# Moving the z statistics, a silu burst and one product between engines in a fused scan and expert kernel

**Profiler page.** How to read it: one execution, slowest core, us unless ns; L and a number is a source line. 1 busy time by engine, 2 the same in 40 slices (tenths; PEclk the granted TensorE clock), 3 DMA queues, 4 the chain that set the end, 5 groups by cost and what they waited for, 6 DMA issues and landing times.

```text
span 192.6 us, 2779 instructions
## 1 busy us (share of the span) xinstructions
PE 159.1 (83%) x904; PEld 133.3 (69%) x904; DVE 151.8 (79%) x300; ACT 118.6 (62%) x241; POOL 133.3 (69%) x127
## 2 busy tenths in 40 slices
PE   7689959497607986997589889987896999989994
PEld 7658856376407965886478668866775888778883
DVE  0589994997999799899978889999699897364411
ACT  3359479989695548955855597594739942361320
POOL 1164798499996999994999999999999730200000
PEclk9999999855965799999999999999999999999999
DMA  5912999289865004410502560000010000010000
GB/s 156 310 44 104 367 442 412 110 334 429 339 219 216 3 0 204 187 49 17 201 0 80 196 218 0 2 2 3 0 54 0 3 0 0 0 54 0 3 22 32
DMA packets 6797, 23.18 MB, mean 120 GB/s; under 512 B 1144, under 2 KB 4096, under 8 KB 4736
## 3 DMA queue, kind: packets, MB, share of 16 engines
q1 hardware_dynamic: 5168, 21.69, 29.1%
q10 hardware_dynamic: 1616, 1.33, 2.2%
HBM read 21.84 MB, written 1.18 MB: 119 GB/s over the span
## 4 chain that ended last, share of the span: by engine, by line
PE 34%; DVE 28%; ACT 16%; POOL 10%; issue 8%; DMA 3%; DVEq 0%; SPq 0%; POOLq 0%
PE wb L1074 7%; PE yb L958 6%; POOL dbu L356 4%; DVE hps L670 4%; POOL ch L366 4%; PE wb L1013 4%; ACT dab L481 4%; DVE conv_h L670 3%; PE wb L1015 3%; PE wb L1014 3%; DVE raw_gs L807 3%; DVE ch L702 3%; DMA conv_h<-in_conv_w_t 3%; DVE dab L680 3%; ACT L582 2%
## 5 line engine op out<-in xcount | busy, mean ns | idle before, releaser
L356 POOL TENSOR_TENSOR dbu<-du,b_rows 128x512 f32<-128x512 f32 x62 | 78.0, 1280 | 2.6 <-DMA b_rows<-bc_hbm 2.3
L481 ACT ACTIVATE dab<-delta,a_neg 128x255 f32<-128x255 f32 x96 | 41.0, 464 | 27.8 <-DVE conv_h L670 15.9
L958 PE MATMUL yb<-consts_sb,ch 128*128 128x128 f32 x256 | 39.9, 293 | 5.7 <-DVE ch L702 4.5
L958 PEld LDWEIGHTS yb<-consts_sb,ch 128*128 128x128 f32 x256 | 33.0, 151 | 12.5 <-DVE ch L702 5.7
L366 POOL TENSOR_TENSOR ch<-conv_h,c_rows 128x512 f32<-128x512 f32 x25 | 32.1, 1283 | 5.3 <-PE yb L958 2.9
L670 DVE TENSOR_TENSOR_SCAN conv_h<-dab,dbu 128x512 f32<-128x512 f32 x25 | 29.8, 1205 | 0.0
L670 DVE TENSOR_TENSOR_SCAN hps<-dab,dbu 128x512 f32<-128x512 f32 x23 | 28.1, 1223 | 1.8 <-ACT dab L481 0.5
L1013 PE MATMUL wb<-whi,ctx_hi 128*128 128x512 f32 x56 | 24.1, 430 | 4.1 <-ACT raw_gs L534 3.4
L1074 PE MATMUL wb<-down_sb,raw_gs 128*128 128x256 f32 x112 | 26.3, 380 | 0.3 <-DVE raw_gs L807 0.3
L1074 PEld LDWEIGHTS wb<-down_sb,raw_gs 128*128 128x128 f32 x112 | 20.3, 190 | 2.8 <-DVE raw_gs L807 0.5
L1015 PE MATMUL wb<-whi,ctx_lo 128*128 128x512 f32 x56 | 22.0, 393 | 0.0
(11 more groups left out here) (150 smaller groups left out, 267.3 us busy)
## 6 DMA issues: line engine op xcount, KB each, us to landing
b_rows<-bc_hbm SPq DMA_DIRECT2D x7, 1024.0 KB, 5.0
c_rows<-bc_hbm SPq DMA_DIRECT2D x7, 1024.0 KB, 4.7
raw_gs<-in_w_gate_up SPq DMA_DIRECT2D x1, 2048.0 KB, 12.7
x_sb<-in_x ACTq DMA_DIRECT2D x1, 1024.0 KB, 8.4
down_sb<-in_w_down SPq DMA_DIRECT2D x1, 1024.0 KB, 16.5
out<-x_sb SPq DMA_DIRECT2D x3, 256.0 KB, 2.1
conv_h<-in_conv_w_t SPq DMA_DIRECT2D x1, 512.0 KB, 5.4
b_rows<-bc_hbm SPq DMA_DIRECT2D x1, 512.0 KB, 7.1
```

Of the source, the lines that this page charges most:

```text
L356: gp.tensor_tensor(halves(dbu[:, g % RING, :]), du[:, b % 2, :, :], row_of(b_rows, b, n), ALU.mult)\
L481: last = act.activation(dst[:, c, 1:L], delta[:, b, c, 1:L], ACT.Exp, scale=a_neg[:, c, n:n + 1])
L958: return pe.matmul(yb[:, o:o + P], src[:, c, t * P:(t + 1) * P], ident, start=start, stop=stop, is_transpose=True)
```

**Old kernel.**

| what | value |
|---|---|
| time, median of 3 runs (lowest to highest) | 194.28 us (193.98 to 194.47) |
| the profiled execution: its own time, its span | 194.77 us, 192.6 us |
| busy over the span: PE, DVE, ACT, POOL | 83%, 79%, 62%, 69% |
| softplus of batch 0 on ScalarE (L608) | 14.22 to 15.13 us |
| one table load of ScalarE | 1.28 us |
| first scan of batch 0 starts | 18.23 us |
| decay 4 on ScalarE (L464) | 21.28 us, lasting 0.87 us |
| C*h of one state: VectorE, GpSimd | 0.69 us, 1.28 us |
| gating of y (L730) of batches 0, 1, 2 on VectorE | 57.27, 94.19, 129.63 us |

**Reference program.**

```python
z = layernorm(x)                                  # mean and variance per token
u = silu(causal_conv(in_proj(ctx)) + conv_b)      # 4 batches, 256 channels, 256 steps
dt_lo, Bm, Cm = split(x_proj(u))
delta = softplus(dt_proj(dt_lo) + dt_b)
for n in range(16):                               # states, written here one by one
    h[n] = scan(h[n] * exp(delta * A[n]) + (delta * u) * Bm[n])
y = (sum(Cm[n] * h[n] for n in range(16)) + D * u) * silu(z)
x = x + tanh(g_xattn) * y
xn = layernorm(x)
w = top2_renormalised(softmax(xn @ router_w))
x = x + tanh(g_ffn) * sum(w[e] * (silu(xn @ gate[e]) * (xn @ up[e])) @ down[e] for e in range(8))
```

**Change tried.**

`z_sums` (eight aggregations and eight additions) leaves the prologue of VectorE and stands in batch 0 behind the second scan; `z_shift`, which needs GpSimd's result, goes from n = 1 to n = 2. GpSimd's `z_inv_std` goes from ahead of the inputs of states 2 and 3 to a place behind the input of state 4. On ScalarE, silu of the convolution for batches 1 and 2 and silu of z for batch 0 go from n = 2 to the top of n = 0, ahead of decay 4; silu for batch 3 goes to n = 4, between two table loads of its own. TensorE's x_proj of batch 3 goes from n = 2 to n = 5. The high weight halves go one state earlier. C*h of state 4 goes from GpSimd to VectorE in batches 2 and 3.

```diff
--- before.py
+++ after.py
@@ -48,12 +48,12 @@
     ON_DVE = [
         list(range(NS)),
         [1, 2, 3, 5, 6, 8, 9, 10, 12, 14, 15],
-        [1, 8, 9, 10, 14, 15],
-        [1, 8, 9, 10, 14, 15],
+        [1, 4, 8, 9, 10, 14, 15],
+        [1, 4, 8, 9, 10, 14, 15],
     ]
 
 
-    HIGH_AT = {6: (0,), 7: (1,)}
+    HIGH_AT = {5: (0,), 6: (1,)}
 
 
     LOW_AT = [8, 9, 10, 11]
@@ -398,6 +398,8 @@
                 for n in range(NS):
                     if n + LEAD < NS:
                         state_input(b, n + LEAD)
+                        if not ffn and n == 0:
+                            z_inv_std()
                     elif proj:
                         state_input(b + 1, n + LEAD - NS)
                     if ffn and n == 3:
@@ -424,7 +426,6 @@
             gp.wait_ge(ld_consts, 32)
             gp.tensor_tensor(diag_d[:, :, :], ident.unsqueeze(1).to_broadcast([P, EC, P]),
                              dcol.unsqueeze(2).to_broadcast([P, EC, P]), ALU.mult).then_inc(diag_ready, 1)
-            z_inv_std()
             for n in range(FIRST, LEAD):
                 state_input(0, n)
             body(0)
@@ -541,16 +542,20 @@
             def body(b):
                 ffn, proj = b > 0, b + 1 < B
                 for n in range(NS):
+                    if not ffn and n == 0:
+                        act.preload_act_table_set(SILU_SET)
+                        for k in range(1, B - 1):
+                            conv_silu(k)
+                        z_silu(0)
+                        act.preload_act_table_set(EXP_SET)
                     lead = DLEAD if ffn else len(first_banks)
                     if n + lead < NS:
                         decay(b, n + lead)
                     elif proj and n + lead - NS < DA:
                         decay(b + 1, n + lead - NS)
-                    if not ffn and n == 2:
+                    if not ffn and n == 4:
                         act.preload_act_table_set(SILU_SET)
-                        for k in range(1, B):
-                            conv_silu(k)
-                        z_silu(0)
+                        conv_silu(B - 1)
                         act.preload_act_table_set(EXP_SET)
                     if not ffn and n == 8:
                         act.preload_act_table_set(SOFTPLUS_SET)
@@ -835,6 +840,8 @@
                         if n == NS - 1:
                             c_times_h(0, n)
                         if n == 1:
+                            z_sums()
+                        if n == 2:
                             z_shift()
                         if n == 8:
                             for k in range(1, B):
@@ -879,7 +886,6 @@
             z_rows(0, B)
             x_proj_out(0)
             z_rows(B, B * TC)
-            z_sums()
             dve.wait_ge(w_read[0], 2)
             dve.wait_ge(w_read[1], 2)
             dve.tensor_tensor(flat(du[:, 0, :, :]), flat(delta[:, 0, :, :]), flat(u[:, 0, :, :]), ALU.mult).then_inc(du_ready, 1)
@@ -1118,8 +1124,10 @@
                         downs_of(b - 2, 2)
                     if not ffn and n == 2:
                         in_proj_of(3)
-                        for k in range(1, B):
+                        for k in range(1, B - 1):
                             x_proj(k)
+                    if not ffn and n == 5:
+                        x_proj(B - 1)
                     if not ffn and n == 8:
                         for k in range(1, B):
                             dt_proj(k)
```

**Forecast.** The prediction took VectorE's scans, interrupted by ScalarE's table bursts, to bound batch 0. It summed 194.3 + 3.2 (delay at scan 13) - 0.2 (state 4) = 197.3, lowered for slack to 197.0 us, range 195.2 to 198.8.

**After the run.** Run time went up by 1.2%.

| | before | after |
|---|---|---|
| time, median of 4 runs each on one chip (lowest to highest) | 194.38 us (193.98 to 194.69) | 196.66 us (196.34 to 197.09) |
| profiled execution: its time, its span | 194.77, 192.6 us | 197.09, 195.1 us |
| DVE, ACT, POOL busy | 151.8, 118.6, 133.3 us | 153.6, 121.3, 130.4 us |

The ratio after to before is 1.012, with a 95% interval of 1.0092 to 1.0148: 2.3 us slower. ScalarE has one more pair of table loads (2 x 1.28 us), GpSimd two products fewer. All ratios in this document leave out two slow runs, one of 200.09 us with the statistics moved alone and one of 196.14 us with the burst split alone.

The account below looks back on a forecast made before the run.

Parts of the forecast that it names:

- Its mechanism: Batch 0: GpSimd's root waits behind state 4's input for B rows; VectorE and ScalarE wait, making scan 4 4.6 us late.
- Sums out of the prologue save 0.8 us ahead of du: VectorE, batch 0: without the sums (0.64 and 0.58 us), du can start about 0.8 us sooner after softplus.
- The root takes 2.02 us and VectorE stands still for some 2.9: Batch 0: GpSimd's root takes 2.02 us, ending near 26.3; VectorE reaches the shift near 23.4 and waits some 2.9 us.
- the sum gave the shift 0.5 us: VectorE, batch 0: the root ends near 26.3 and scan 3, behind the shift, starts near 26.8.
- scan 4, forecast near 30.0: Batch 0: behind silu of z (1.12 us), table load (1.28) and decay 4 (0.87), scan 4 starts 4.6 us late.
- The new split of ScalarE's silu burst wins back the old wait of 2.4 us at scan 7: Batch 0: splitting removes VectorE's 2.42 us wait for a decay, so scan 7 is late by 4.6 - 2.4 = 2.2 us.
- If the root were ready in time, the removed 2.4 us would count in full and give 191.9 us: Strongest opposite case: root ready before VectorE reaches the shift, only the removed 2.4 us counts, about 191.9 us; faster 0.09.
- The second burst pushes scan 13 back by another 1 us, to 3.2 us late: ScalarE, batch 0: two loads, one silu and the high weights delay decay 12 and the softplus burst by another 1 us.
- The rest runs without gaps and carries the delay to the end: Batches 1 to 3: VectorE runs almost without gaps and carries the 3.2 us delay to the end.
- The sum of 197.3 us: Whole kernel: 194.3 + 3.2 - 0.2 = 197.3; some slack may absorb a little, so 197.0.
- The product of state 4 on VectorE is free: Batches 2 and 3: the product falls into VectorE's 1.62 us wait for the transposed xn, costing nothing.
- That it gives 0.2 us: Batches 2 and 3: the 1.28 us freed on GpSimd shortens VectorE's waits little, perhaps 0.2 us in all.

**Why the prediction was right, and where its steps were off.**

The change made the kernel 2.3 us slower (196.66 us from 194.38); the prediction said 197.0, in a range of 195.2 to 198.8. Its mechanism held; the sizes did so in part by luck, since errors cancelled, as told step by step. States are numbered from 0, and "scan 3" is VectorE's scan of state 3 in batch 0. Some times are counted from the start of the softplus of batch 0, which moved from 13.59 to 15.16 us between the eight profiled executions; none of the changes touches the work ahead of it.

**The main cause is the place of z's inverse root on GpSimd.** (z is the layernorm of x. VectorE makes its sums, GpSimd takes the inverse root of the variance, VectorE makes the shift from it, and ScalarE needs the shift for silu of z.) The root was put behind the input of state 4, which waits for B rows from DRAM, and two engines that work in order then wait for it. In the trace the sums were ready at 21.1 us, the B rows let GpSimd go on at 22.44, and the root ran from 23.68 to 25.33. VectorE stood still 2.51 us ahead of the shift, and ScalarE 4.50 us ahead of silu of z, with decay 4 behind it. Three runs show it. The statistics (sums, root and shift) moved alone took 197.29 us against 194.11 (ratio 1.0104, interval 1.0029 to 1.0179). The whole change with the same root, but with the shift and silu of z placed so late that nobody waits, took 194.40 against 194.11. The whole change with the statistics put back took 194.03 against 194.15. The position behind the B rows is the larger part: with the root one input sooner the time was 195.30 us and scan 3 came 2.5 us sooner. In the trace the rest came over ScalarE, whose silu of z, table load and decay 4 still stood behind the shift: scan 4 was 2.65 us late from the softplus. How much ScalarE's wait would cost alone was not tried; VectorE's is enough by itself, since with the statistics moved alone, and no burst ahead of decay 4, scan 13 came as late as in the whole change.

**Sums out of the prologue save 0.8 us ahead of du: nearly so.** The gap from the end of softplus to du fell from 0.82 to 0.10 us, which is 0.72. It was lost again at the next stop, since the sums now stand between the scans.

**The root takes 2.02 us and VectorE stands still for some 2.9: both too large.** The root took 1.65 us at its new place and the wait was 2.51. That error was made good by one the other way: the sum gave the shift 0.5 us, about what it took before (0.46), and it took 1.24. So scan 3, forecast near 26.8, started at 26.52, and scan 4, forecast near 30.0, at 29.94. That is closer than it should be, because softplus started 0.63 us sooner in the trace after. Counted from softplus, scan 3 came at 12.93 us for 12.6, and scan 4 at 16.35 for 15.8.

**The new split of ScalarE's silu burst wins back the old wait of 2.4 us at scan 7: this held.** That wait is gone, and scan 7 was 2.06 us late for 2.2 forecast. But it is won back from a delay that the same change made. With the statistics moved alone, scan 13 and the gating of y in all four batches come at the same times as in the whole change, within 0.05 us from the softplus. So under the late root the split is worth nothing.

**If the root were ready in time, the removed 2.4 us would count in full and give 191.9 us: neither came.** The root ended 2.5 us after VectorE had got to the shift. With the split alone, where nobody waits for the root, scan 7 came 1.93 us sooner and scan 13 only 1.25, since the wait ahead of scan 13 grew from 1.44 to 2.13 us. The time was 194.41 us, with a shortest run of 192.62.

**The second burst pushes scan 13 back by another 1 us, to 3.2 us late: it was 0.7 us.** Scan 13 was 2.73 us late as the timelines have it, and 3.36 counted from the softplus, which started 0.63 us sooner in the trace after. In the same count scan 7 was 2.69 us late, so the step between them is 0.7 us.

**The rest runs without gaps and carries the delay to the end: not wholly.** Batch 1 took 36.03 us from gating to gating and not 36.92; VectorE's 0.63 us wait for the transposed xn in it is gone. Batch 2 took 36.01 and not 35.44. Both go with TensorE's clock, as told below, and together they brought 2.74 us late down to 2.43. This was not foreseen. The sum of 197.3 us had 0.3 us taken off for slack, for which no row stood; from the softplus gating of batch 3 was 3.06 us late, and the medians differ by 2.3.

**The product of state 4 on VectorE is free: as far as shown, yes. That it gives 0.2 us: not shown.** Alone it took 194.13 us against 194.11, with an interval of 0.9 us of gain to 0.6 us of loss, and the wait into which it falls shrank from 1.62 to 1.03 us.

**What to carry to other kernels.**

When a small step of a chain is moved to another engine's queue, ask what the instruction ahead of it in that queue waits for: here a root of 1.65 us took on the arrival time of a DMA it has nothing to do with, and two other engines took it on from there. When a producer moves later, its consumers have to move by as much; with the shift and silu of z placed later, the same work took 194.40 us against 194.11, within the noise. A gain that removes a wait must be counted in the schedule that the rest of the change leaves, since the split burst was worth nothing under the late root.

**What the runs showed that I had not expected.**

**A tiny operation of VectorE that lasts as long as GpSimd's.** The shift has 8 elements per partition and reads two tensors in SBUF. It took 0.46 us before, 1.24 after, 1.24 with the shift placed two states later, and 1.06 with the root ahead of the input of state 4. It ends each time as a GpSimd product ends. Timelines of the kernel before (20.5 to 22 us) and of the kernel after (24 to 27.5 us):

```profile
20.31 1.29 POOL L356 TENSOR_TENSOR dbu<-du,b_rows 128x512 f32<-128x512 f32 x1
...
21.16 0.46 DVE L653 SCALAR_TENSOR_TENSOR znm<-zmv,zrs 128x8 f32<-128x8 f32 x1
```

```profile
25.29 2.51 POOL L356 TENSOR_TENSOR dbu<-du,b_rows 128x512 f32<-128x512 f32 x2
25.36 1.24 DVE L658 SCALAR_TENSOR_TENSOR znm<-zmv,zrs 128x8 f32<-128x8 f32 x1 [2.51 <-POOL zrs L341]
```

Before, the product ends at 21.60 and the shift at 21.62. After, the first of two products ends near 26.55 and the shift at 26.60. The scans beside the same products, which have one input in PSUM, keep their 1.27 us. The Trainium skill, "SBUF — State Buffer", section "Who interferes with whom", says that a VectorE instruction with two SBUF inputs contends with a GpSimd instruction that reads SBUF, and that the later one waits until the first is done. The trace agrees.

**TensorE's granted clock moved single steps by half a microsecond and more.** Views by stretch (PEclk is the third column from the end) of the kernel after, 98 to 104 us; of the kernel before, 96 to 100 us; and of the split alone, 8 to 13 us:

```profile
98.00:100.00 2.00, 2.00 (x12) 1.71 (x11) 1.97 (x5) 0.28 (x1) 1.92 (x4) 0.73 0.00 0
100.00:102.00 2.00, 2.00 (x7) 1.54 (x6) 2.00 (x3) 1.53 (x4) 1.84 (x4) 0.50 0.00 0
102.00:104.00 2.00, 2.00 (x16) 1.92 (x15) 0.50 (x1) 1.43 (x5) 2.00 (x3) 0.92 0.04 8
```

```profile
96.00:98.00 2.00, 2.00 (x14) 1.85 (x13) 1.97 (x6) 0.13 (x1) 1.92 (x4) 1.00 0.00 0
98.00:100.00 2.00, 1.47 (x11) 1.12 (x9) 2.00 (x2) 1.53 (x4) 1.84 (x4) 1.00 0.00 0
```

```profile
8.00:13.00 5.00, 4.88 (x26) 4.58 (x26) 3.91 (x9) 0.71 (x2) 2.30 (x2) 0.66 0.43 147
```

After an idle stretch of 2.14 us in TensorE, the clock fell to 0.50, which is 1.2 GHz, in batch 2 of the kernel after; in the kernel before, after 2.13 us idle at the same place, it stayed at 1.00, which is 2.4 GHz. Eight products with the down weights (L1080 after, L1074 before) took 3.27 us for 1.89, the transposes of xn began at 102.85 though xn was ready at 102.15, and batch 2 took 0.57 us longer. TensorE's rows, after and then before:

```profile
98.56 3.27 PE L1080 MATMUL wb<-down_sb,raw_gs 128*128 128x256 f32 x8
```

```profile
96.71 1.89 PE L1074 MATMUL wb<-down_sb,raw_gs 128*128 128x256 f32 x8
```

With the statistics moved alone batch 2 also took 36.02 us; with state 4 alone, or the split alone, batch 2 took 35.4 and batch 3 0.56 us more than before. So half a microsecond wanders between batches from one execution to the next. In batch 1 it went the other way. In both kernels the clock was 0.50 from 60 to 64 us and 0.9 from 64 to 68; before, the transposes of xn ran at 63.61 us and took 1.06, after, they ran at 65.64 and took 0.66. In the split alone the clock was 0.66 in the convolution from 8 to 13 us, where it was 1.00 before, and softplus started 0.94 us later; the trace with the shift and silu of z placed later had 0.66 there too, and these two have the latest softplus of the eight (15.16 and 14.87 us). Where the clock was 1.00 the gain shows: with the statistics put back and the split kept, softplus started at 13.64 us and that execution took 192.81 us, and with state 4 alone moved, also from 13.64 us, it took 193.72. Whether a change of the order makes such a fall more likely was not tried, and so it stays open why the 1.25 us of the split do not show in the median of its ten runs.
